# A third bank for the scores, value products joined at the end of a step, and one side bank used in the middle of a step

### What does this kernel compute?

```python
scores = jnp.einsum('bhqd,bhkd->bhqk', q, k) / jnp.sqrt(jnp.float32(HD))
scores = jnp.where(causal[None, None], scores, -jnp.inf)
attn = jax.nn.softmax(scores, axis=-1)
ctx = jnp.einsum('bhqk,bhkd->bhqd', attn, v)
...
x = x + _L0_attn_a_ref(_layernorm(x, axis=-1), ...)
x = x + _L0_ffn_ref(_layernorm(x, axis=-1), ...)
x = x + _L0_attn_b_ref(_layernorm(x, axis=-1), ...)
x = x + _L0_ffn_ref(_layernorm(x, axis=-1), ...)
```

### What does the change do?

The scores go round three banks in place of two. The bank for that comes from `T_BANK`, whose transposes now use `X_BANK`, with every other side use. The two halves of a value product become one matmul for each head over the whole width, behind the fourth head. The transposes and the side matmuls move from the end of a step to its middle, behind the second head. ScalarE and VectorE take the side results out at the end of the same step, and not over the next. The steps of the side uses are placed anew, so that none meets a transpose.

```diff
-S_RING = 2
+S_RING = 3
...
-    place_side(GPB * (_b + 1), 0, 1, _first, (0, 1, 5, 6), (10, 11, 12, 15))
-    place_side(GPB * (_b + 1), 0, 1, _second, (7, 8, 13, 14), (18, 19, 20, 22))
-    place_side(GPL + GPB * (_b + 1), 1, None, _first, (0, 1, 6, 8), ())
-    place_side(GPL + GPB * (_b + 1), 1, None, _second, (5, 7, 11, 12) if _b == 0 else (4, 5, 9, 10), ())
+    place_side(GPB * (_b + 1), 0, 1, _first, (0, 2, 6, 7), (12, 14, 16, 17))
+    place_side(GPB * (_b + 1), 0, 1, _second, (4, 5, 9, 11), (18, 19, 21, 23))
+    place_side(GPL + GPB * (_b + 1), 1, None, _first, (0, 2, 6, 7) if _b == 0 else (0, 1, 6, 8), ())
+    place_side(GPL + GPB * (_b + 1), 1, None, _second, (4, 5, 9, 11) if _b == 0 else (4, 5, 9, 10), ())
+PARTS_AT, CTX_AT = (8, 1), (10, 3)
...
-        MAX_BANK, S_BANK, O_BANK, X_BANK, T_BANK = 0, M_RING, 5, 6, 7
+        MAX_BANK, S_BANK, O_BANK, X_BANK = 0, M_RING, 6, 7
...
 # ScalarE
-                if j != 1:
-                    return
-                kind, l, i = SIDE.get(u - 1, (None, None, None))
+                kind, l, i = SIDE.get(u, (None, None, None)) if j == J - 1 else (None, None, None)
...
 # VectorE
+                kind, l, i = SIDE.get(u, (None, None, None))
+                if kind in ("o", "ffn") and j == J - 1:
+                    products, bias, done, _site = added(kind, l, i)
+                    dve.wait_ge(products, posted(l, i))
+                    dve.wait_ge(*bias)
+                    nc.vector.tensor_tensor(tiles(x_sb, i), tiled(side_bank(u)), tiles(x_sb, i), ALU.add) \
+                        .then_inc(done, 1)
+                if kind == "v" and j >= J // 2:
+                    for tile in range(2 * (j - J // 2), 2 * (j - J // 2) + 2):
+                        bias_v(l, i, tile, X_BANK)
...
-                    if t == 2 and 0 <= N < GROUPS:
-                        copy_parts(N, 0)
-                    if t == 9 and N + 1 < GROUPS:
-                        copy_parts(N + 1, 1)
...
+                        if j == J - 1 and t == PARTS_AT[1] and 0 <= N < GROUPS:
+                            copy_parts(N, 0)
+                        if j == J - 1 and t == PARTS_AT[0] and N + 1 < GROUPS:
+                            copy_parts(N + 1, 1)
+                        if j == J - 1 and t == CTX_AT[1] and 0 < N < GROUPS:
+                            finish_ctx(N - 1, 0)
+                        if j == J - 1 and t == CTX_AT[0] and 0 <= N < GROUPS:
+                            finish_ctx(N, 1)
...
 # TensorE
-                w = width(t) // 2
-                q0, p0 = CHUNK - width(t) + half * w, half * w
+                w = width(t)
...
                 for j in range(J):
                     jk = 0 if G < GPL else j
-                    ins = nc.tensor.matmul(bank[O_BANK][VW * j:VW * (j + 1), q0:q0 + w], vg[G % BUFS][:, kt, jk, :],
-                                           probs[u % P_RING][:, j, p0:p0 + w], start=(t == C_STEPS[c][0] and half == 0),
-                                           stop=(t == C_STEPS[c][-1] and half == 1))
-                if half == 1:
-                    ins.then_inc(pv_done, 1)
+                    ins = nc.tensor.matmul(bank[O_BANK][VW * j:VW * (j + 1), CHUNK - w:CHUNK], vg[G % BUFS][:, kt, jk, :],
+                                           probs[u % P_RING][:, j, 0:w], start=(t == C_STEPS[c][0]), stop=(t == C_STEPS[c][-1]))
+                ins.then_inc(pv_done, 1)
...
-                        if j % 2 == 1 and PV_LAG <= u < GROUPS * NSTEP + PV_LAG:
-                            product(u - PV_LAG, j // 2)
-                    for at, G, cc, transpose in ((1, N, 0, transpose_parts), (3, N - 1, 0, transpose_ctx),
-                                                 (8, N + 1, 1, transpose_parts), (10, N, 1, transpose_ctx)):
-                        if t == at and 0 <= G < GROUPS:
-                            pe.wait_ge(*t_left)
-                            t_left = transpose(G, cc)
-                    if u in SIDE:
-                        b = side_bank(u)
-                        pe.wait_ge(*x_left[b])
-                        x_left[b] = use(*SIDE[u], b)
+                        if j == 1:
+                            if N == GROUPS and u < GROUPS * NSTEP + PV_LAG:
+                                product(u - PV_LAG)
+                            for at, G, cc, transpose in ((PARTS_AT[1], N, 0, transpose_parts), (CTX_AT[1], N - 1, 0, transpose_ctx),
+                                                         (PARTS_AT[0], N + 1, 1, transpose_parts), (CTX_AT[0], N, 1, transpose_ctx)):
+                                if t == at and 0 <= G < GROUPS:
+                                    pe.wait_ge(*x_left[X_BANK])
+                                    x_left[X_BANK] = transpose(G, cc)
+                            if u in SIDE:
+                                b = side_bank(u)
+                                pe.wait_ge(*x_left[b])
+                                x_left[b] = use(*SIDE[u], b)
+                    if PV_LAG <= u < GROUPS * NSTEP:
+                        product(u - PV_LAG)
```

More of the change, by code:

```diff
@@ L117 @@
     _first, _second = PER_BATCH * _b + 1, PER_BATCH * _b
-    place_side(GPB * (_b + 1), 0, 1, _first, (0, 1, 5, 6), (10, 11, 12, 15))
-    place_side(GPB * (_b + 1), 0, 1, _second, (7, 8, 13, 14), (18, 19, 20, 22))
-    place_side(GPL + GPB * (_b + 1), 1, None, _first, (0, 1, 6, 8), ())
-    place_side(GPL + GPB * (_b + 1), 1, None, _second, (5, 7, 11, 12) if _b == 0 else (4, 5, 9, 10), ())
+    place_side(GPB * (_b + 1), 0, 1, _first, (0, 2, 6, 7), (12, 14, 16, 17))
[3 more added lines that the diff above has]
+PARTS_AT, CTX_AT = (8, 1), (10, 3)
+assert not any(u % NSTEP in PARTS_AT + CTX_AT for u in SIDE if u >= 0 and u < GROUPS * NSTEP)
 QUANTISE = NSTEP
@@ L194, in hybrid @@
         bank = [ctx.enter_context(nc.psum_tensor(f"bank{i}", [P, CHUNK], F32)) for i in range(8)]
-        MAX_BANK, S_BANK, O_BANK, X_BANK, T_BANK = 0, M_RING, 5, 6, 7
-        assert S_RING == 2 and J % S_RING == 0
+        MAX_BANK, S_BANK, O_BANK, X_BANK = 0, M_RING, 6, 7
+        assert S_RING == 3 and PER % S_RING == 0
         HEAD_BANK = {"q": (0, 1), "k": (2, 3), "v": (4, 5), "ln_T": (6, 7)}
@@ L264, in score_bank @@
             ring = S_RING + M_RING
-            return (S_BANK, S_BANK + 1, *range(MAX_BANK, S_BANK))[n % ring], (e - S_RING if n < S_RING else e - ring)
+            return (*range(S_BANK, O_BANK), *range(MAX_BANK, S_BANK))[n % ring], (e - S_RING if n < S_RING else e - ring)
         def group(G):
@@ L392, in _ @@
                                      tiles(x_sb, i)).then_inc(out_done, 16)
-                    if t == 2 and 0 <= N < GROUPS:
+                    if t == PARTS_AT[1] and 0 <= N < GROUPS:
                         send_max_rows(N, 0)
@@ L599, in side @@
                     act.wait_ge(attnT_psum, posted(l, i))
-                    nc.scalar.copy(xnT[:, i, :], bank[side_bank(u - 1)][:, :]).then_inc(attnT_done, 1)
+                    nc.scalar.copy(xnT[:, i, :], bank[side_bank(u)][:, :]).then_inc(attnT_done, 1)
                 if kind == "ffn_ln_T":
-                    copy_xnT(2 * l + 1, i, side_bank(u - 1))
+                    copy_xnT(2 * l + 1, i, side_bank(u))
                 if kind == "ln_T":
                     copy_xnT(2 * l, i, X_BANK)
+                if j != 1:
+                    return
                 for ago, action in ((7, round_part0), (9, round_part1)):
@@ L716, in side, with added @@
             def side(u, j):
-                kind, l, i = SIDE.get(u - 1, (None, None, None))
[L719 to L731, removed]
+                def added(kind, l, i):
+                    if kind == "o":
+                        return o_proj, (o_bias, prepared(l, i)), x_attn, 2 * l + 1
+                    return ffn_psum, (ffn_bias, posted(l, i)), x_ffn, 2 * l + 2
@@ L732, in side @@
+                kind, l, i = SIDE.get(u - 1, (None, None, None))
+                if kind in ("o", "ffn"):
+                    _products, _bias, done, site = added(kind, l, i)
+                    if site < 2 * LAYERS:
+                        if j == 0:
                             dve.wait_ge(done, posted(l, i))
[L733 to L736, removed]
+                        some_stats(site, i, (j,))
+                        if j == J - 1:
@@ L737, in side @@
                             all_stats(site, i)
-                if kind == "v":
-                    bias_v(l, i, j, X_BANK)
                 if kind == "ab" and j == 0:
@@ L752, in copy_parts @@
                     dve.wait_ge(max_rows[c], G * 16 * J)
-                nc.vector.tensor_copy(top_partsT[c][:, :], bank[T_BANK][0:J * PARTS, 0:CHUNK // 2].bitcast(BF16)) \
+                nc.vector.tensor_copy(top_partsT[c][:, :], bank[X_BANK][0:J * PARTS, 0:CHUNK // 2].bitcast(BF16)) \
                     .then_inc(partsT_done, 1)
@@ L759, in finish_ctx @@
                 E = halves(G, c)
-                psum = bank[T_BANK][:, :].rearrange("p (t j e) -> p t j e", t=CT, j=J)
```

(17 more changed lines are left out.)

### What did one profiled run look like?

One profiled execution on the slowest core, in us unless ns is written; L12 is line 12 of the kernel. 1 busy time (PEld: TensorE's weight loads), 2 busy tenths in 40 slices (PEclk: granted clock), 3 DMA queues, 4 the chain that ended last, 5 costly groups with the idle time before them and its releaser, 6 DMA issues.

```text
span 644.3 us, 14204 instructions
## 1 busy us (share of the span) xinstructions
PE 561.3 (87%) x5124; PEld 238.2 (37%) x5186; DVE 486.5 (76%) x1652; ACT 399.0 (62%) x913; POOL 247.2 (38%) x424
## 2 busy tenths in 40 slices
PE   4105799999999999999899999999799999999975
PEld 2101333343434344443334344443334354334334
DVE  4775888888888877878788886878688877888113
ACT  2110177667676768668576767677466766776851
POOL 6253675131313145675303244784304142213123
PEclk9656889999999999999999999999899999999995
DMA  7432223001010101120320201221220201200001
GB/s 194 118 105 84 51 67 97 23 28 33 18 45 4 49 2 35 49 84 26 100 70 8 75 2 40 70 83 52 76 64 13 73 5 47 62 3 2 3 1 33
DMA packets 18421, 32.16 MB, mean 50 GB/s; under 512 B 2320, under 2 KB 13232, under 8 KB 16624
## 3 DMA queue, kind: packets, MB, share of 16 engines
q1 hardware_dynamic: 17568, 30.42, 16.2%
q10 hardware_dynamic: 784, 0.84, 0.6%
HBM read 19.32 MB, written 7.34 MB: 41 GB/s over the span
## 4 chain that ended last, share of the span: by engine, by line
PE 69%; ACT 10%; DVE 8%; DMA 6%; issue 3%; SPq 2%; POOL 1%; another core or an unknown queue 0%; ACTq 0%; DVEq 0%; POOLq 0%
PE bank L929 23%; PE bank L976 18%; PE bank L984 16%; ACT probs L646 6%; PE bank L856 4%; PE bank L907 2%; PE bank L850 2%; DVE masked L826 2%; PE bank L892 2%; DMA rot<-rot 2%; DMA scratch_q<-qk_parts 2%; DVE top_lo L831 1%; DMA qg<-top_partsT 1%; ACT xn L573 1%; ACT ctxT L616 1%
## 5 line engine op out<-in xcount | busy, mean ns | idle before, releaser
L646 ACT ACTIVATE probs<-bank 128x512 f32<-128x512 f32 (+3 forms) x768 | 337.7, 491 | 159.0 <-PE bank L976 125.3
L984 PE MATMUL bank<-kg,qg 125*128 125x512 bf16 (+3 forms) x768 | 245.9, 333 | 54.9 <-DMA kg<-scratch_k 36.8
L826 DVE CUSTOM_DVE_ANT_0 masked<-bank,causal 128x256 bf16<-128x256 f32 (+3 forms) x512 | 228.2, 485 | 75.6 <-PE bank L984 73.7
L976 PE MATMUL bank<-qg,kg 128*128 128x512 bf16 (+3 forms) x706 | 220.4, 329 | 4.1 <-ACT probs L646 2.8
L929 PE MATMUL bank<-probs,vg 128*32 128x256 f32 (+3 forms) x3072 | 204.3, 338 | 3.4 <-ACT ctxT L616 1.1
L831 DVE TENSOR_REDUCE top_lo<-bank 128x1 f32<-128x512 f32 x256 | 163.5, 683 | 28.8 <-PE bank L984 28.5
L539 POOL TENSOR_SCALAR_AFFINE_SELECT probs<-probs 128x512 f32<-128x512 f32 x128 | 81.4, 636 | 269.9 <-ACT probs L646 269.9
L976 PEld LDWEIGHTS bank<-qg,kg 128*128 128x128 bf16 x768 | 72.1, 97 | 147.6 <-ACT probs L646 106.2
L929 PEld LDWEIGHTS bank<-probs,vg 128*32 128x32 f32 x3072 | 60.6, 108 | 125.1 <-issue 94.9
L984 PEld LDWEIGHTS bank<-kg,qg 125*128 125x128 bf16 x768 | 75.8, 99 | 83.7 <-issue 42.3
L826 DVE DVE_READ_ACCUMULATOR2_ANT top<- 128x1 f32 x512 | 41.7, 81 | 0.0
(11 more groups left out here) (65 smaller groups left out, 365.2 us busy)
## 6 DMA issues: line engine op xcount, KB each, us to landing
qg<-scratch_q SPq DMA_DIRECT2D x48, 192.0 KB
kg<-scratch_k SPq DMA_DIRECT2D x24, 192.0 KB
rot<-rot SPq DMA_DIRECT2D x32, 128.0 KB, 2.4
scratch_k<-qk_parts SPq DMA_DIRECT2D x8, 384.0 KB, 2.6
scratch_q<-qk_parts SPq DMA_DIRECT2D x8, 384.0 KB, 2.9
turn<-in_tables SPq DMA_DIRECT2D x4, 512.0 KB
qg<-top_partsT SPq DMA_DIRECT2D x128, 3.0 KB
kg<-scratch_k SPq DMA_DIRECT2D x24, 48.0 KB
```

The costliest lines, as they stand in the source:

```text
L646: nc.scalar.activation(probs[u % P_RING][:, j, 0:width(t)], bank[score_bank(e)[0]][:, 0:width(t)], ACT.Exp, scale=SCALE).then_inc(exp_done, 1)
L826: nc.vector.tensor_tensor_reduce(masked[:, m % M_RING, 0:w], bank[MAX_BANK + m % M_RING][:, 0:w], causal[:, CHUNK - w:CHUNK], 1.0, LOWEST, ...
L976: nc.tensor.matmul(bank[sbank][:, 0:w], kg[k][:, jk, P * kt:P * (kt + 1)], qg[k][:, j, q0:q0 + w], start=True, stop=True).then_inc(scores, 1)
L984: nc.tensor.matmul(bank[MAX_BANK + m % M_RING][:, 0:mw], qg[k1][0:MAX_ROW, j, P * T:P * (T + 1)], kg[k1][0:MAX_ROW, jk, key:key + mw], sta ...
```

### What were the times without the change?

| | |
|---|---|
| median of 3 runs | 646.14 us (645.56 to 647.4) |
| the profiled execution's own time | 646.08 us |
| its span | 644.3 us |
| mean granted TensorE clock | 0.949 of full speed |
| TensorE busy | 561.3 us (87%) |
| VectorE busy | 486.5 us (76%) |
| ScalarE busy | 399.0 us (62%) |
| GpSimd busy | 247.2 us (38%) |

### What was predicted before the run?

TensorE's issue order was taken to bound the kernel where the change acts. The terms summed as 646 - 46 (join) + 3 (last group) + 14 (breaking in) + 5 (VectorE) - 3 (third bank) = 619 us, range 604 to 636 us.

### Did it help?

The edit saved 1.1% of the run time.

The changed kernel takes 639.82 us (median, 637.92 to 640.2) against 646.77 us for the kernel before in the same runs: ratio 0.9886, 95% interval 0.9857 to 0.9915. Predicted were 619 us, 604 to 636 us. The side was right and the size was not: about 7 us were gained where 27 were forecast.

A forecast was written before the change was run, and what follows sets the result against it.

The forecast's parts named there:

- The side: Sign of the whole kernel's change: faster by over 0.3% at 0.87, within 0.3% at 0.04, slower at 0.09.
- The saving of the join: TensorE's value product: joining its halves removes one f32 entry and exit per step, 0.24 us, 46 us at most over 192 steps.
- about 3 us of slack: Score banks: the slack of the third one returns about 3 us.
- The cost of breaking into the stream: Transposes and side matmuls inside TensorE's bf16 stream: about 115 blocks at 0.10 to 0.14 us each give back 12 to 16 us.
- their wait at 0.52 us as before: TensorE in mid-step 10: the wait for the context's copy, 0.52 us, stays, as the transposes there want that copy.
- The way to the other side: One side bank, emptied late, stops TensorE mid-step: 0.4 us in 115 blocks, VectorE binding, about 662 us; slower given 0.09.
- VectorE comes near to binding: Full steps: four VectorE reductions take 2.73 us against TensorE's new 2.86, with more work in steps 1 and 3; 5 us lost.

### Why the prediction had the side right and the size wrong

**The main cause of the outcome.** A step is one block of 128 keys for the four heads of a group; 12 steps make a group and 16 groups the run. Joining the value product's halves saves TensorE one entry into and one exit from the f32 product in each full step, and the kernel after is 17.6 us slower with the halves put back. More than half of what the change would have brought was lost at one place: the transposes of the row maxima, moved to the middle of step 8, reach TensorE before their input. TensorE stood 12.1 us there in all. With those transposes alone put back behind the product the kernel took 627.5 us in place of 639.8, a gain of 12.3 us; against 646.9 us before, that is 19 us where the change as made gained 7 and 27 had been forecast.

**The saving of the join, 0.24 us a full step.** Right for a full step of 512 columns: 3.10 us became 2.85. It was multiplied by all 192 steps, which gave 46 us, and there it was mis-sized. In the narrow steps 6, 7, 9 and 11 (128 to 384 columns) a group without side work got back 0.10 + 0.16 and lost 0.06 + 0.06: 0.14 us net where four times 0.24 were entered. Three score banks hold three of a burst of four short products, and the fourth waits about 0.30 us in step 7 until ScalarE has read the first. When the product was placed into that wait, by issuing it behind the third head in steps 6, 7 and 11, the kernel got slower by 12 us, while the wait of step 8's transposes grew by 10.7 us. With these at the step's end it was still slower by 10 us, so this wait is not simply a loss that can be taken back.

**The third bank, "about 3 us of slack".** The prediction treated it as a small bonus, with no row for the 3 us. It is the condition of the join: the join alone, with two banks, took 663.1 us, 16 us slower than before, since TensorE waited for ScalarE's read of the first score product in each burst. The third bank and the moves without the join took 657.5 us, 11 us slower. Together they gave 639.8. The two parts don't add; either one alone loses. The Trainium skill, PSUM — Partial Sum Buffer, section "Specifications (TRN2)", counts 8 banks a partition. This kernel uses all of them, three for scores, three for maxima, one for sums and one for side work, so the third score bank had to come from one of the side banks.

**The cost of breaking into the stream, 12 to 16 us.** The step that failed. It counted an entry of 0.10 to 0.14 us for each of about 115 blocks and took each block's input as ready. The size of the entry holds in sum for the other blocks: in a group without side work steps 1, 3 and 10 got back 0.02, 0.29 and 0.09 us where three joins were to bring 0.72, so the three blocks cost 0.32 us. The prediction asked after the input of one block alone, the context's transposes, and put their wait at 0.52 us as before. That 0.52 us is ScalarE's copy as the chain shows it; TensorE began the product behind it 0.38 us after the start of its last matmul, where 0.20 us is usual in that step, so it stood some 0.2 us. It did not ask after the transposes of the maxima: in step 8 they depend on VectorE's last maximum of step 7, a merge of 0.62 us and four GpSimd operations, a chain of 2.05 us that ended 1.58 us after step 8's start, where TensorE is in mid-step after 0.97 us. In the kernel before, TensorE came to them about 2.5 us after the step's start, 0.75 us behind the end of the chain, and its waits have no line for them.

**The way to the other side.** It named TensorE standing in mid-step, and gave the shared side bank as the reason at 0.4 us for each of 115 blocks, 662 us in all (its terms add up to 665). The standing is real, the reason mostly another: a late input, 12.1 us of it in the 16 waits of step 8 and 4.1 us in 11 waits for the context's copy. Waits for the shared bank are there too, 7.1 us in 11 places. No run gives the second side bank back or puts the side uses at their old steps, so the price of these two parts of the change is not shown.

**VectorE comes near to binding, 5 us.** Not borne out for a group without side work: its full steps without transposes, 2 and 4, ran at 2.89 and 2.79 us, TensorE's own pace. In the whole run VectorE did come nearer. Its idle time ahead of the 512-column reductions was 28.8 us before and is 12.0 us after, and its share of the chain that ended last went from 8 to 17%, the most of it in groups with side work. The reductions and the chain, each of the kernel before and then of the kernel after:

```profile
L831 DVE TENSOR_REDUCE top_lo<-bank 128x1 f32<-128x512 f32 x256 | 163.5, 683 | 28.8 <-PE bank L984 28.5
L833 DVE TENSOR_REDUCE top_lo<-bank 128x1 f32<-128x512 f32 x256 | 161.9, 681 | 12.0 <-PE bank L988 11.0
PE 69%; ACT 10%; DVE 8%; DMA 6%; issue 3%; SPq 2%; POOL 1%; another core or an unknown queue 0%; ACTq 0%; DVEq 0%; POOLq 0%
PE 56%; DVE 17%; POOL 7%; ACT 7%; DMA 6%; issue 4%; SPq 2%; ACTq 0%; POOLq 0%; DVEq 0%
```

What that costs in time no run shows by itself.

**What stays open.** With step 8 mended the time is 627.5 us, 8.5 above the forecast. The groups without side work don't account for that: in that kernel such a group takes 29.28 us for 31.04 before, and sixteen times 1.76 us would be 28 us, where 19.4 were measured. By the traces most of the rest is lost elsewhere. The five groups with side work gained 4.4 us together in place of 8.8. The two groups on either side of the layer's boundary took 65.2 us for 64.6 before, where 3.5 us less would be in line with the others. No run tried either place.

The boundary shows in the kernel after as well. The gap between the start of TensorE's last value product and the first score product behind it, which waits for rows that come by DMA, is 4.36 us where it was 2.79. TensorE arrives there 1.9 us earlier (315.7 for 317.6), while the first of these DMAs is issued only 0.9 us earlier (312.87 for 313.79).

### What carries over to other kernels?

Before a block is moved earlier in an in-order queue, trace its input back to the last instruction of the same engine that feeds it, and compare that chain's length with the distance left; an end-of-step place may be what hid it. When work is merged to save switches, the rest of the step becomes one burst: the ring that feeds the other engines needs a bank for the burst's length, and a saving read from full steps must not be multiplied over the short ones. Parts of a change that each lose alone can win together, so that undoing one at a time tells more than adding one at a time.

### What did the runs show of the hardware?

A gap in TensorE's stream that grew by 1.6 us was followed by a lower clock. These are the first instructions of TensorE behind its gap at the layer's boundary, first of the kernel before, where the matmul that goes with this weight load has no record (gap 2.79 us, from 317.6), then of the kernel after (4.36 us, from 315.7):

```profile
320.40 0.10 PEld L976 LDWEIGHTS bank<-qg,kg 128*128 128x128 bf16 x1 [2.85 <-DMA qg<-top_partsT]
```

```profile
320.08 0.61 PE L980 MATMUL bank<-qg,kg 128*128 128x512 bf16 x1 [3.88 <-DMA qg<-top_partsT]
```

And these are windows behind and over the end of the gap, in the same order. The columns are the window and its us, busy us of PE, PEld, DVE, ACT and POOL, granted clock, DMA share, GB/s:

```profile
320.00:328.00 8.00, 7.21 (x66) 2.78 (x68) 6.74 (x16) 6.14 (x12) 0.00 (x0) 1.00 0.00 0
```

```profile
318.00:326.00 8.00, 5.92 (x20) 1.67 (x20) 3.11 (x9) 3.05 (x6) 0.00 (x0) 0.57 0.01 4
```

The mean granted clock was 1.00 (2.4 GHz) in the first and 0.57 in the second, where 6.8 us were granted at 1.2 GHz. The clock fell while TensorE still stood, at 318.7 us. The step behind the gap took 4.54 us, where the same step takes 2.42 us in other groups without side work. The kernel before shows the same once, behind a gap of 3.83 us from 460.0 us.

The length of the gap alone does not tell it. With step 8's transposes put back, TensorE stood 2.08 us from 372.2 us for VectorE's copy out of the shared side bank, and 3.4 us at 1.2 GHz followed. A gap of 2.07 us from 231.9 us, in the same run, was followed by none.

At this boundary, reaching the place sooner cost twice: by the longer gap and by the slower stretch behind it.
